# A transformer block on one core: GpSimd makes the next sequence's low parts between its two normalisations instead of behind them

## The diff under test

In every double step with p = 6 that has a sequence ahead of it, GpSimd subtracts for `h_lo` and, if the next is a cross attention sequence, for `c_lo` ahead of the second normalisation of the step, and no longer behind it. What is computed, and by which engine, stays the same.

```diff
             def step(b, p, part, stage):
-                for pair in (p, p + 1):
-                    if alive(part, pair, NORMED):
-                        normalise(b, pair)
+                if alive(part, p, NORMED):
+                    normalise(b, p)
+                if ahead(part, stage) and p == 6:
+                    low_h(b + 1)
+                    if stage_ahead(part, stage) == CROSS:
+                        low_context(b + 1 - n)
+                if alive(part, p + 1, NORMED):
+                    normalise(b, p + 1)
                 if part != FIRST and p == 4:
                     residual(b - 1, stage_behind(part, stage))
...
-                if ahead(part, stage) and p == 6:
-                    low_h(b + 1)
-                    if stage_ahead(part, stage) == CROSS:
-                        low_context(b + 1 - n)
                 if part == DRAIN and p == 2:
```

## The computation

```python
def _attn(x, ctx, Wq, Wk, Wv, Wo, bo):
    q = (x @ Wq).reshape(b, n, HEADS, DHEAD)
    k = (ctx @ Wk).reshape(b, m, HEADS, DHEAD)
    v = (ctx @ Wv).reshape(b, m, HEADS, DHEAD)
    sim = jnp.einsum('bihd,bjhd->bhij', q, k) * scale
    attn = jax.nn.softmax(sim, axis=-1)
    out = jnp.einsum('bhij,bjhd->bihd', attn, v).reshape(b, n, INNER)
    return out @ Wo + bo
h = _ln(x, g1, be1)
x = _attn(h, h, Wq1, Wk1, Wv1, Wo1, bo1) + x
h = _ln(x, g2, be2)
x = _attn(h, context, Wq2, Wk2, Wv2, Wo2, bo2) + x
h = _ln(x, g3, be3)
y = h @ Wp + bp
a, gate = (y[..., :FF_HID], y[..., FF_HID:])
x = a * jax.nn.gelu(gate, approximate=False) @ W2 + b2 + x
```

## Where the time went without the edit

| what | value |
|---|---|
| median of 3 runs | 3017.26 us (3015.1 to 3019.78) |
| the profiled execution | 3011.38 us, span 3009.6 us, granted clock 0.995 |
| TensorE matmul busy | 2946.9 us, 98% of the span |
| VectorE busy | 2272.5 us, 76% |
| ScalarE busy | 1851.5 us, 62% |
| GpSimd busy | 1427.6 us, 47% |
| normalisation on GpSimd (line 602) | 512 of 1894 ns, 969.6 us |
| DMA | 640.80 MB, mean 213 GB/s |

### One profiled run, no edit

How to read it: one execution, slowest core, us unless ns; L and a number is a source line. 1 busy time by engine, 2 the same in 40 slices (tenths; PEclk the granted TensorE clock), 3 DMA queues, 4 the chain that set the end, 5 groups by cost and what they waited for, 6 DMA issues and landing times. The chain is left out here.

```text
span 3009.6 us, 75831 instructions
## 1 busy us (share of the span) xinstructions
PE 2946.9 (98%) x25480; PEld 2577.1 (86%) x25480; DVE 2272.5 (76%) x3346; ACT 1851.5 (62%) x5618; POOL 1427.6 (47%) x976
## 2 busy tenths in 40 slices
PE   7999999999999999999999999999999979999999
PEld 6888888888888888788888888888888868888888
DVE  5777777777777777788888888888888856566664
ACT  6666666666666666667777777777777742322322
POOL 4555555555555555555555555555555531111110
PEclk9999999999999999999999999999999989999999
DMA  8788888888888877788888888888888851111211
GB/s 241 223 244 243 246 244 243 245 243 245 244 243 244 245 244 239 244 264 259 257 258 257 253 257 256 257 256 255 255 257 257 249 154 56 56 63 63 69 56 36
DMA packets 475244, 640.80 MB, mean 213 GB/s; under 512 B 58944, under 2 KB 405952, under 8 KB 474944
## 3 DMA queue, kind: packets, MB, share of 16 engines
q1 hardware_dynamic: 473824, 639.96, 70.4%
q10 hardware_dynamic: 1376, 0.27, 0.1%
HBM read 338.57 MB, written 301.47 MB: 213 GB/s over the span
## 5 line engine op out<-in xcount | busy, mean ns | idle before, releaser
L602 POOL TENSOR_TENSOR at_probs<-at_probs,at_row_inv 128x1024 f32<-128x1024 f32 x512 | 969.6, 1894 | 1049.6 <-DVE at_row_inv L807 1049.6
L653 ACT ACTIVATE at_probs<-at_ps_s,at_neg_max 128x256 f32<-128x256 f32 x2048 | 940.5, 474 | 177.7 <-DVE at_neg_max L780 153.9
L780 DVE TENSOR_REDUCE at_neg_max<-at_ps_s 128x4 f32<-128x1024 f32 x512 | 624.4, 1220 | 195.9 <-PE at_ps_s L955 192.1
L799 DVE STREAM_TRANSPOSE at_blocks<-at_probs 128x1024 f32<-128x1024 f32 x512 | 630.0, 1231 | 2.0 <-POOL at_probs L602 1.7
L974 PE MATMUL at_ps_o<-at_probs_t,at_v 128*64 128x256 f32 x4096 | 501.5, 387 | 2.6 <-DMA at_probs_t<-at_turns 2.3
L706 ACT ACTIVATE at_qk_hi<-at_ps_qk 128x512 fp32r<-128x512 f32 x512 | 305.8, 597 | 303.9 <-PE at_ps_s L955 184.3
L887 PE MATMUL at_ps_qk<-at_h_hi,w_hi 128*128 128x256 f32 x1536 | 428.4, 302 | 12.5 <-ACT at_h_hi L676 5.0
L653 ACT ACTIVATION_READ_ACCUMULATOR at_probs<-at_ps_s,at_neg_max 128x1 f32 x2048 | 423.1, 207 | 0.0
L974 PEld LDWEIGHTS at_ps_o<-at_probs_t,at_v 128*64 128x64 f32 x4096 | 272.3, 137 | 149.9 <-issue 5.5
L887 PE MATMUL at_ps_qk<-at_h_hi,w_lo 128*128 128x256 f32 x1536 | 397.3, 281 | 0.0
L887 PEld LDWEIGHTS at_ps_qk<-at_h_hi,w_hi 128*128 128x128 f32 x1536 | 290.1, 189 | 118.2 <-issue 105.6
(11 more groups left out here) (107 smaller groups left out, 6615.2 us busy)
## 6 DMA issues: line engine op xcount, KB each, us to landing
at_turns<-at_blocks SPq DMA_DIRECT2D x2048, 128.0 KB, 2.5
at_probs_t<-at_turns SPq DMA_DIRECT2D x512, 512.0 KB, 4.5
at_xt<-in_x SPq DMA_DIRECT2D x32, 256.0 KB, 5.5
at_xres<-in_x SPq DMA_DIRECT2D x32, 256.0 KB, 3.5
after_self_attention<-at_yout SPq DMA_DIRECT2D x32, 256.0 KB, 2.6
at_xt<-after_self_attention SPq DMA_DIRECT2D x32, 256.0 KB, 5.5
at_xres<-after_self_attention SPq DMA_DIRECT2D x32, 256.0 KB, 3.7
after_cross_attention<-at_yout SPq DMA_DIRECT2D x32, 256.0 KB, 2.6
```

The lines of the kernel that those rows point to most:

```text
L602: pool.tensor_tensor(tile, tile, scale, ALU.mult).then_inc(probs_ready, 1)
L653: last = act.activation(probs[:, slot % 2, h, t], scores[:, slot % 2, h, t], ACT.Exp, bias=neg_max[:, slot % 2, i:i + 1], accum_out=row_su ...
L780: nc.vector.tensor_reduce(neg_max[:, slot].rearrange("p (h t) -> p h t", h=2), scores[:, slot], AX_X, ALU.max, negate=True).then_inc(neg_m ...
L799: nc.vector.transpose(blocks[:, slot].rearrange("p (j a q) -> p a j q", j=QUADS, q=QUAD), probs[:, slot].rearrange("p h t (k j q) -> p (h ...
```

## On the chip

Slower: a run takes 0.82% more time than it did.

| what | before | after |
|---|---|---|
| median | 3017.52 us (3013.43 to 3020.48, 6 runs) | 3040.74 us (3038.51 to 3045.1, 6 runs) |
| ratio | | 1.0082, 95% interval 1.0072 to 1.0093 |
| profiled execution, span | 3011.38, 3009.6 us | 3040.65, 3038.8 us |
| granted clock | 0.995 | 0.994 |
| TensorE matmul busy | 2946.9 us | 2954.8 us |

The kernel is 23.2 us slower by the medians. A sequence's length is the step from one `h_hi` on ScalarE to the next: in cross attention from 1271.09 to 2380.05 before, from 1274.16 to 2407.26 after. VectorE is busy 27 us more, with the same instructions.

The account below looks back on a forecast made before the run. TensorE was taken to bound both attention stages (98% busy); 31 ends of a sequence at 0.75 us make 23 us, 3017 + 23 = 3040, taken as 3039 us, 8 in 10 between 3007 and 3044.

Parts of the forecast that it names:

- other side: Cross attention ends: VectorE gets in ahead of the normalisation, packed part ends 0.9 us earlier, 3009 us; chance of faster 0.29.
- this side: Cross attention ends: VectorE arrives 0.07 us too late, held for the whole normalisation, ends 0.77 us later; chance of slower 0.60.

## Review

### Why the prediction was right, and where its other side was mis-sized

**The forecast.** It said 3039 us, because VectorE's packed low part would be shut out by the whole second normalisation; measured were 3040.74 us against 3017.52 before, and the mechanism is the one forecast.

**Main cause.** At each end of a cross attention sequence, VectorE's 64x256 subtraction for the packed low part of the context took 2.14 us instead of 1.33 and ended 0.80 us later, and TensorE, which came to its first product with it 0.81 us after the first matmul of the sequence (2015.25 - 2014.44), now comes to it after 1.56 us (2035.17 - 2033.61). The cause is not that the normalisation comes later. With one more wait on GpSimd, which let VectorE write the packed part first and started the normalisation a further 0.63 us later, that subtraction took 0.42 us and the kernel 2997.33 us, 43 us less than the changed kernel.

**The two engines exclude each other.** The prediction read this from the trace of before: the subtraction took 0.42 us alone and 1.33 when it met GpSimd's `h_lo`, always ending 0.33 us behind the start of GpSimd's next instruction, and `c_lo` then took 0.92 instead of 0.72. The runs showed it in three lengths: held under nearly all of a normalisation the subtraction took 2.14 us; with only `h_lo` moved ahead, so that it arrived with 1.12 us of the normalisation left, 1.45; with the normalisation cut into two instructions, and held under the first, 1.28. By the Trainium skill (SBUF — State Buffer, Who interferes with whom), "A DVE instruction with two SBUF inputs contends with a GpSimd instruction that reads SBUF"; the traces agree, with the three lengths just given. The same section has VectorE operations with at most one SBUF input, outside its 2-port modes, go free. The trace agrees for two: in the changed kernel VectorE's `TENSOR_REDUCE`, which reads PSUM, took 1.23 us under `h_lo` (2031.13), and its `qk_lo`, which reads one side from PSUM, 0.68 under `c_lo` (2032.27), both as before the change.

**Who arrives first.** The prediction worked out that the normalisation would start 0.07 us ahead of VectorE, and said that the outcome turned on that. Measured were 0.04 us (2032.94 and 2032.98), at an end of a sequence like nearly all others (the subtraction took 2.135 us at the median, 2.137 at the longest). The same section of the Trainium skill says "Issue order, not op shape, decides who blocks": the trace agrees at 0.04 us. A side decided by 0.04 us is in part luck: had VectorE been ready that much earlier, it would have gone first. The forecast had 60 in 100 for this side, which was fair for so thin a margin.

**The size.** Forecast were 31 ends at 0.75 us, 23 us. TensorE came to the packed part 0.75 us later (1.56 instead of 0.81 us), and a sequence took 0.80 us more (36.97 to 37.77 us on the mean of 30). There are 32 such ends: the last one lies behind these 30, and the first, at the seam from self to cross attention, cost 1.2 us (39.37 to 40.58 us from one `h_hi` to the next; the subtraction now takes 1.70 us there instead of 0.42). That makes 26 us of the 29.2 by which the two profiled spans differ; the other 3 lie ahead of cross attention and behind it, and the profiled run of before was 6 us under its median. The medians differ by 23.2 us. Executions of one kernel spread over some 7 us, and what takes up the 3 us between 26 and 23.2 is not shown.

**Self attention.** Forecast was nothing, as `h_lo` came early enough before. With the change at the ends with a self attention sequence ahead alone the kernel took 3015.1 us, ratio to before 0.9999 (0.9989 to 1.0008), with the normalisation 1.46 us later.

**What was mis-sized: the other side.** For VectorE getting in first, the prediction named 3009 us, as waits of TensorE behind the packed part, 0.1 to 0.3 us a sequence, would go. When it was made to get in first, the kernel took 2997.33 us, and a sequence 36.24 instead of 36.89 us (means of the last 29): 0.65 us, over twice the highest figure named. Almost none of that is a wait for the packed part itself, to which TensorE comes 0.80 us after the first matmul of the sequence (2004.40 - 2003.60) instead of 0.81. The gain lies in three waits further on. In the trace of before they hardly show: each is a first matmul behind a wait, with 0.38 or 0.39 us instead of 0.28 (2015.79, 2017.23 and 2018.96; the row at 2014.44 is the first matmul of the sequence, from which the stretch is counted, and the two VectorE rows are what was waited for):

```profile
2014.44 0.39 PE L887 MATMUL at_ps_qk<-at_h_hi,w_hi 128*128 128x256 f32 x1
...
2015.79 0.39 PE L887 MATMUL at_ps_qk<-at_c_lo,w_hi 128*128 128x256 f32 x1
...
2016.52 0.66 DVE L812 TENSOR_TENSOR at_o_lo<-at_ps_o,at_o_hi 128x512 fp32r<-128x512 f32 x1
...
2017.23 0.39 PE L989 MATMUL at_ps_y<-w_hi,at_o_hi 128*128 128x256 f32 x1
...
2018.26 0.65 DVE L789 TENSOR_TENSOR at_qk_lo<-at_ps_qk,at_qk_hi 128x512 fp32r<-128x512 f32 x1
...
2018.96 0.38 PE L887 MATMUL at_ps_qk<-at_h_hi,w_hi 128*128 128x256 f32 x1
```

and in the kernel where VectorE comes first they are gone:

```profile
2003.60 0.38 PE L889 MATMUL at_ps_qk<-at_h_hi,w_hi 128*128 128x256 f32 x1
...
2004.86 0.28 PE L889 MATMUL at_ps_qk<-at_c_lo,w_hi 128*128 128x256 f32 x1
...
2006.11 0.28 PE L991 MATMUL at_ps_y<-w_hi,at_o_hi 128*128 128x256 f32 x1
...
2007.55 0.29 PE L889 MATMUL at_ps_qk<-at_h_hi,w_hi 128*128 128x256 f32 x1
```

From the first matmul of the new sequence to that of its second pair of heads (to `h_hi` times `wq` at 2018.96 and 2007.55) it was 4.52 us before (2018.96 - 2014.44) and 3.95 there (2007.55 - 2003.60), 0.57 of the 0.65. The first of the three waits is for GpSimd's `c_lo`, which ended at 2015.73, 0.06 ahead of the matmul at 2015.79; it went because `c_lo` was moved ahead, and in the changed kernel it is gone too (0.28 us at 2035.75). The other two are VectorE's. It works in program order, so the maxima, `o_lo` and `qk_lo` behind the held subtraction were late in their turn: `o_lo` ended at 2017.18, 0.05 ahead of the matmul at 2017.23, and `qk_lo` at 2018.91, 0.05 ahead of that at 2018.96. From the matmul ahead of each wait to the second one behind it, it took 0.35, 0.39 and 0.53 us before and 0.23, 0.24 and 0.24 there. So the prediction named the waits behind the held operation and gave them too little: the chain of VectorE operations behind the held one carries most of the gain.

### What to carry to other kernels

Ahead of moving an instruction of GpSimd, look for VectorE operations with two SBUF inputs that arrive near it, and work out under which GpSimd instruction they will then arrive: what VectorE loses is the rest of that one instruction, and 0.04 us can decide it. A VectorE operation that takes a multiple of its shortest time at the same shape (here 1332 ns at the median against 422) may be held, although its record counts as busy: here it was; letting it go first, by a wait on the engine with slack, was worth 0.6% here against the kernel before. Where a held operation stands ahead of others on an engine in program order, price the whole chain behind it, for the gain as well as for the loss.

### What the runs showed of the hardware

- VectorE does get in between two GpSimd instructions that follow each other with no gap: before the change, `c_lo` was ready to start at 2014.81, the held subtraction ended at 2015.14, and `c_lo` took 0.92 us instead of 0.72. So an instruction boundary on GpSimd is worth having: the same normalisation cut in two shortened the hold from 2.14 to 1.28 us and gave back all that the change had cost (3015.09 us against 3040.74).
- An operation of GpSimd with one full input and one broadcast along the row (the normalisation, 128x1024 by 128x4) holds VectorE off to its end, 1.81 of its 1.85 us after the arrival at 0.04, just as `h_lo`'s, with two full inputs, does.
- The lateness of that normalisation by up to 2.67 us (3.27 against 0.60 us after the start of `h_hi`) did not show in the time: the kernel with the latest one is the fastest.
